# Two joints between stages of a two-layer attention kernel: other PSUM banks for the last coupling layer, side pieces at other pairs, and a norm chain cut in three

**Trace summary.** One profiled execution on the slowest core, in us unless ns is written; L12 is line 12 of the kernel. 1 busy time (PEld: TensorE's weight loads), 2 busy tenths in 40 slices (PEclk: granted clock), 3 DMA queues, 4 the chain that ended last, 5 costly groups with the idle time before them and its releaser, 6 DMA issues.

```text
span 879.4 us, 21895 instructions
## 1 busy us (share of the span) xinstructions
PE 786.2 (89%) x9238; PEld 302.1 (34%) x9238; DVE 419.0 (48%) x884; ACT 827.2 (94%) x921; POOL 225.6 (26%) x272
## 2 busy tenths in 40 slices
PE   4769999899999999999999999997988988978976
PEld 2322434234343434433343433222332323323322
DVE  7731275464657662677537588996021121131132
ACT  7769999999999999999999996769999999999996
POOL 5401120121212041111303021203234334334333
PEclk9969999999999999999999999997999999999999
DMA  7892020110210300203000016100202113022000
GB/s 189 288 285 49 2 78 2 39 40 2 78 46 6 126 2 14 90 25 111 16 3 25 26 44 207 42 25 1 70 9 89 40 52 89 15 75 90 13 1 25
DMA packets 31947, 53.42 MB, mean 61 GB/s; under 512 B 5481, under 2 KB 16361, under 8 KB 31849
## 3 DMA queue, kind: packets, MB, share of 16 engines
q1 hardware_dynamic: 31848, 52.01, 18.8%
HBM read 31.29 MB, written 20.71 MB: 59 GB/s over the span
## 4 chain that ended last, share of the span: by engine, by line
PE 71%; ACT 18%; DVE 7%; issue 4%; DMA 0%; SPq 0%; DVEq 0%; ACTq 0%
PE c_ps L1182 27%; PE c_ps L1165 13%; ACT c_ring L1874 12%; PE c_ps L112 10%; PE c_ps L2027 8%; PE c_ps L2066 8%; ACT c_ring L959 3%; PE c_ps L1592 1%; DVE early L1537 1%; DVE c_th L463 1%; PE c_ps L1607 1%; ACT xs L1881 1%; PE c_ps L1599 1%; ACT c_ring L1395 1%; DVE y L1540 1%
## 5 line engine op out<-in xcount | busy, mean ns | idle before, releaser
L959 ACT ACTIVATE c_ring<-c_ps 128x1024 f32<-128x1024 f32 x512 | 473.7, 1032 | 7.3 <-PE c_ps L1165 7.0
L1182 PE MATMUL c_ps<-c_ring,vt 128*18 128x256 f32 (+1 forms) x3072 | 272.3, 457 | 0.0
L1874 ACT ACTIVATE c_ring<-c_ps 128x1024 f32<-128x1024 f32 x288 | 267.9, 1070 | 2.4 <-PE c_ps L2027 2.0
L2066 PE MATMUL c_ps<-c_ring,vt 128*18 128x384 f32 (+3 forms) x1672 | 152.7, 467 | 2.4 <-issue 0.9
L1165 PE MATMUL c_ps<-q_st,k_st 32*128 32x512 f32 x1024 | 131.4, 501 | 25.5 <-ACT c_ring L959 20.5
L1899 POOL TENSOR_SCALAR_AFFINE_SELECT c_ring<-c_ring 128x512 f32<-128x512 f32 x128 | 84.3, 677 | 182.3 <-ACT c_ring L1874 182.3
L1182 PEld LDWEIGHTS c_ps<-c_ring,vt 128*18 128x18 f32 x3072 | 64.9, 97 | 143.0 <-issue 103.1
L2027 PE MATMUL c_ps<-q_st,k_st 32*128 32x512 f32 (+3 forms) x768 | 80.0, 418 | 35.1 <-ACT c_ring L1874 31.9
L1165 PEld LDWEIGHTS c_ps<-q_st,k_st 32*128 32x128 f32 x1024 | 50.5, 183 | 142.1 <-ACT c_ring L959 132.8
L980 POOL TENSOR_TENSOR early<-early 128x512 f32<-128x512 f32 x32 | 38.4, 1201 | 176.3 <-DVE early L1103 176.3
L2027 PEld LDWEIGHTS c_ps<-q_st,k_st 32*128 32x128 f32 x768 | 39.8, 186 | 106.3 <-ACT c_ring L1874 94.4
(11 more groups left out here) (242 smaller groups left out, 774.3 us busy)
## 6 DMA issues: line engine op xcount, KB each, us to landing
q_st<-q_hl SPq DMA_DIRECT2D x48, 256.0 KB
k_st<-k_hl SPq DMA_DIRECT2D x48, 256.0 KB
q_hl<-parts SPq DMA_DIRECT2D x10, 512.0 KB, 4.1
k_hl<-parts SPq DMA_DIRECT2D x10, 512.0 KB, 4.3
q_hl<-c_ring SPq DMA_DIRECT2D x4, 512.0 KB, 3.8
k_hl<-c_ring SPq DMA_DIRECT2D x4, 512.0 KB, 4.6
out_dram<-x SPq DMA_DIRECT2D x7, 256.0 KB, 3.7
x<-in_L_attn_x_dram SPq DMA_DIRECT2D x3, 512.0 KB, 5.8
```

The costliest lines, as they stand in the source:

```text
L959: nc.scalar.activation(probs[t % RING][:, 2 * pair:2 * pair + 2, :], scores[unit % SLOTS][:, :, :], ACT.Exp).then_inc(expd, 1)
L1182: ins = nc.tensor.matmul(o_ps[32 * h:32 * h + 2 * W9, c0:c1], vt[b % 2][:, kt, gp, h, W9 * gs:W9 * gs + 2 * W9], probs[t % RING][:, h, c0: ...
L1874: nc.scalar.activation(probs[t % RING][:, first:first + 2, :], scores[unit % SLOTS][:, :, :], ACT.Exp).then_inc(expd, 1)
L2066: ins = nc.tensor.matmul(o_ps[32 * h:32 * h + 2 * W9, q0:q0 + w], vt[b % 2][:, kt, gp, h, W9 * gs:W9 * gs + 2 * W9], probs[t % RING][:, h, ...
```

**Starting point.**

- time, median of 3 (lowest to highest): 882.53 us (880.74 to 882.54)
- the profiled execution's own time: 881.24 us
- span of its profile: 879.4 us
- ScalarE busy (ACT): 827.2 us, 94%
- TensorE busy (PE): 786.2 us, 89%
- VectorE busy (DVE): 419.0 us, 48%
- GpSimd busy (POOL): 225.6 us, 26%
- first attention's exponentials (L959): 512, busy 473.7 us, idle before them 7.3 us
- second attention's exponentials (L1874): 288, busy 267.9 us, idle before them 2.4 us
- mean granted TensorE clock: 0.985

**Computes.**

```python
xn = _layernorm(x)
s = _L0_attn_ref(xn, ...)        # 16 heads of 8 channels, plain softmax attention, out projection, residual
g = _silu(_L0_ffn_ref(xn, ...))  # relu^2 FFN, then 5 spiking steps
x = x + s * g
xn = _layernorm(x)
s = _L1_attn_ref(xn, ...)        # causal attention with a slope term per head, out projection
g = _silu(_L1_ffn_ref(xn, ...))  # below
x = x + s * g

def _L1_ffn_ref(x, ...):
    gf = _global_net(x.mean(axis=1, keepdims=True), ...)
    out = x
    for _ in range(NUM_CYCLES):                      # 3
        tf = _coupling_net(out, ...)                 # gelu, gelu, gelu, sigmoid; 128 -> 128 -> 64 -> 32 -> 1
        combined = 0.7 * gf + 0.3 * tf
        coupling = BASE_COUPLING + adaptive_range * (combined - 0.5) * 2.0
        out = out + coupling * _twist(out)
    return out
```

**Change tried.** Three things change. In the second joint, the last layer of the last coupling round writes `pa` in place of `pb`, so that its tanh read `pa`; the second attention's slots are numbered so that slot 0 is in `pb` and slots 1 and 2 are the two halves of `pa`, and each slot's first unit waits for what frees its own banks (the last round's third gelu, first tanh, second tanh). The memset of `o_ps` on VectorE comes before the last round's first twist, where it stood between the last two. The first step's scores are issued in two halves, with a side piece between them. Second, the side pieces of the second attention stand at other pairs: the "v" piece of one half at pair 0, whole, in place of pairs 10 and 11; "mix" of the batch before at 3 and 4 in place of 4 and 5; "z" at 7 to 10 in place of 6 to 9; the tanh and gates that follow them move by a step or two. Third, the layer norm chain at the end of each batch of the first attention (half 0) is dealt out over three pairs with six links each, in place of two with nine.

```diff
@@ first attention, DVE
                     for k in range(HALF_NORM_OPS):
-                        if r == at + k // 9:
+                        if r == at + k // (9 if hf else 6):
@@ middle
+    def narrow(n):
+
+        return pa if n == ROUNDS - 1 else ps[n % 2]
+
...
-            nc.scalar.activation(t, ps[z][:, 2 * k:2 * k + 2, :], ACT.Tanh, bias=half_b[:, 0:1],
+            nc.scalar.activation(t, narrow(n)[:, 2 * k:2 * k + 2, :], ACT.Tanh, bias=half_b[:, 0:1],
                                  scale=0.5).then_inc(squashed[z], 1)
@@ middle, DVE
         room["dve_branch"](dve)
+        dve.wait_ge(*room["freed"][0])
+        nc.vector.memset(room["o_ps"], 0.0).then_inc(room["o_clear"], 1)
         twist(ROUNDS - 1, 0)
-        dve.wait_ge(*room["drained"])
-        nc.vector.memset(room["o_ps"], 0.0).then_inc(room["o_clear"], 1)
         twist(ROUNDS - 1, 1)
@@ middle, PE, last_layer
+            if n == ROUNDS - 1:
+                pe.wait_ge(squashed[1 - z], squash_count(n - 1, "t1"))
             for q in range(4):
                 rows = slice(H2 * q, H2 * q + H2)
-                ins = nc.tensor.matmul(ps[z][:, q, :], w4_all[rows, :], h3[rows, :], start=True, stop=True,
+                ins = nc.tensor.matmul(narrow(n)[:, q, :], w4_all[rows, :], h3[rows, :], start=True, stop=True,
                                        tile_position=(H2 * q, 0))
...
         last_layer(ROUNDS - 1)
-        pe.wait_ge(squashed[0], squash_count(ROUNDS - 2, "t1"))
...
-    room["freed"] = [(squashed[1], squash_count(ROUNDS - 1, f"t{k}")) for k in range(2)]
+    room["freed"] = [(squashed[1], squash_count(ROUNDS - 1, name)) for name in ("g3", "t0", "t1")]
@@ second_fills
+        if b == 0:
+            fill("v", B - 1, 0, 0)
         if 0 < b < B:
-            fill("mix", b - 1, 1, 4, 5)
+            fill("mix", b - 1, 1, 3, 4)
         if b < B:
-            fill("z", b, 0, 6, 7)
-            fill("z", b, 1, 8, 9)
+            fill("z", b, 0, 7, 8)
+            fill("z", b, 1, 9, 10)
         if b == 0:
-            fill("v", B - 1, 0, 10, 11)
-            fill("v", B - 1, 1, 12, 13)
+            fill("v", B - 1, 1, 13, 14)
         if b < B:
             fill("mix", b, 0, 15, 16)
@@ second_attention
-    TANH_AT = (17, 21)
-    GATE_AT = (10, 12)
+    TANH_AT = (19, 23)
+    GATE_AT = (10, 13)
...
-    scores, o_ps, side = room["scores"], room["o_ps"], room["side"]
+    o_ps, side = room["o_ps"], room["side"]
+    scores = [room["scores"][n] for n in (2, 0, 1)]
@@ second_attention, PE, score (now score(t, places=range(G)))
                 if unit >= SLOTS:
                     pe.wait_ge(expd, unit - SLOTS + 1)
-                elif unit == SLOTS - 1:
-                    pe.wait_ge(*room["freed"][0])
+                elif 2 * (unit % 2) in places:
+                    pe.wait_ge(*room["freed"][unit])
...
-                for place, i in enumerate(order):
+                for place in places:
+                    i = order[place]
...
             elif kind == "v":
-                pe.wait_ge(*room["freed"][1])
...
-            if even < S:
+            if pair == 0:
+                score(0, (0, 1))
+                for one in pieces_at(pair):
+                    piece_of(*one)
+                score(0, (2, 3))
+            elif even < S:
                 score(even)
```

More of the change, by code:

```diff
@@ L2002, in pe_part, with score @@
     def pe_part(pe):
-        def score(t):
+        def score(t, places=range(G)):
             b, r = divmod(t, PER1)
@@ L2030, in score @@
                         ins.then_inc(scored, 1)
-            if ends_capped:
+            if ends_capped and G - 1 in places:
                 cap(len(pieces) - 1).then_inc(scored, 1)
@@ L2096, in pe_part @@
                 product(even - 1 - LAG1, 1)
-            for one in pieces_at(pair):
+            for one in pieces_at(pair) if pair > 0 else ():
                 piece_of(*one)
```

**Effect.** Change in run time: -0.29%.

The changed kernel took 879.2 us (median of 8, 877.47 to 880.24) beside 882.51 us for the kernel before (median of 8, 880.74 to 882.76). The ratio is 0.9971, with a 95% interval of 0.9963 to 0.998; it is taken over all executions, and the quotient of the two medians alone is 0.9962. Timed once more on another chip the ratio was 0.9962 (0.995 to 0.9974), 879.16 beside 882.42 us. The profiled execution took 879.83 us and spans 878.0 us.

A forecast was written before the change was run, and what follows sets the result against it. The prediction took ScalarE's exponentials to bound the kernel where the change acts. It summed 1.7 (second attention) + 0.4 (second joint) + 0.6 (first joint) = 2.7 us off 882.5, forecasting 879.8 us, range 878.0 to 882.0.

The forecast's parts named there:

- second joint: Between first and second attention: the moved piece fills part of TensorE's 2.63 us idle time; 0.4 us taken.
- second attention: Gaps between ScalarE's exponentials in batches 0 to 3: closing them counted as 1.9 us, taken as 1.7.
- The step that a gap of g costs g + 0.1 us: ScalarE's exponentials: starts 0.92 us apart, each lasting about 1.02, so a gap shown costs about 0.1 us more.
- The mechanism of the gaps: Second attention: exponential 22 waits behind pair 5's side piece, 24 behind a quarter product drawn forward; about 0.56 us a batch.
- the new pairs open no gaps of their own: Second attention: the side pieces' new pairs put full-width blocks beside them; no size of its own.
- first joint: Ahead of VectorE's evacuation, three fewer chain links free about 0.6 us; ScalarE's 0.52 us wait costs 0.62; 0.6 taken.
- the same work in total: First joint: nothing else on VectorE grows, given with the 0.6 us taken there.
- even odds: Second joint: whether TensorE's clock holds after the moved piece fills idle time was called even; 0.4 us taken.
- The slower ending: Second joint's 32 matmuls at half clock delay the second exponential some 1.5 us, new pairs open gaps: 884.5 us; slower 0.06.

**Why the prediction was right, and where a term was off.**

The forecast was 879.8 us (range 878.0 to 882.0) against 882.5, faster, by 1.7 us in the second attention, 0.4 in the second joint and 0.6 in the first. The time measured was 879.2 us (ratio 0.9971, 0.9963 to 0.998), and the direction and the range held. That the number came within 0.6 us is in part luck: the stages of the trace show 2.1 of the 2.7 us forecast, and the rest of the measured gain is seen in none of them.

**The main cause is the places of the side pieces in the second attention.** They closed seven gaps of 0.15 to 0.22 us in ScalarE's row of exponentials. In the kernel before, TensorE came late there with the scores because side pieces, and quarters of products issued early for their sake, stood ahead of them. With the side pieces alone moved, the stretch from the ninth exponential to the end of the last took 262.69 us, with the whole change 262.65, before 264.28: 1.6 us, where 1.7 were forecast. The step that a gap of g costs g + 0.1 us, since exponentials start 0.92 us apart and last 1.02, fits the trace before: across the seven gaps they start 1.17 to 1.26 us apart. By that step the seven, which show 1.3 us, cost 2.0; the forecast counted 1.9 and took 1.7 without a reason. What it left out is that closing a gap does not give back all of it: at the same seven places exponentials still start 0.95 to 1.02 us apart after the change, so that each place gave 0.22 to 0.25 us and not its whole cost. That 1.7 lies so near 1.6 is luck.

**The mechanism of the gaps was right.** It was that one exponential of a batch waits behind a side piece and the next late one behind a quarter of a product, issued early because the pair has a piece. TensorE's timeline before, at the end of pair 5 and in pair 6 of the second batch:

```profile
685.81 0.84 PE L2066 MATMUL c_ps<-c_ring,vt 128*18 128x384 f32 x8
686.47 0.62 PE L112 MATMUL c_ps<-wo_x,on 128*32 128x128 f32 x16
687.02 0.50 PE L2027 MATMUL c_ps<-q_st,k_st 32*128 32x256 f32 x6
...
687.91 1.27 PE L2066 MATMUL c_ps<-c_ring,vt 128*18 128x512 f32 x16
689.12 0.50 PE L2027 MATMUL c_ps<-q_st,k_st 32*128 32x512 f32 x4
```

And after:

```profile
685.33 1.05 PE L2074 MATMUL c_ps<-c_ring,vt 128*18 128x512 f32 x8
686.32 0.50 PE L2035 MATMUL c_ps<-q_st,k_st 32*128 32x256 f32 x6
...
687.21 1.05 PE L2074 MATMUL c_ps<-c_ring,vt 128*18 128x512 f32 x8
688.19 0.51 PE L2035 MATMUL c_ps<-q_st,k_st 32*128 32x512 f32 x4
```

Before, three quarters of a product (0.84 us) and a side piece (0.62) stood ahead of the scores at 687.02, and their exponential came 0.20 us late; after, one whole product (1.05) stands there. Ahead of the scores at 689.12 stood a product with a quarter of the next one, 1.27 us, and after, 1.05. With that quarter alone left in its later place the gap at this second place went in all four batches and the one at the first stayed at 0.21 us, for 0.91 of the 1.6 us. The first place is shown less directly: no run moved its piece alone, but batch 0 has no piece there, and before the change it has no gap there either. That the new pairs open no gaps of their own also held.

**The first joint was right in its mechanism and a little small.** The forecast was that three links of the norm chain fewer ahead of VectorE's evacuation of k would free 0.6 us. From the evacuation of q to that of k it took 5.27 us before and 4.66 after. With the chain alone in three parts the 0.52 us gap before the last two exponentials went, which is the 0.62 us forecast as 0.6, and the stage up to the first Gelu was 0.91 us shorter in all. The 0.3 us more were missed: the same cut also puts VectorE's evacuation of v1 earlier (before, it began 9.62 us after the evacuation of q, at 528.22 us; after, 8.64 us behind it, at 527.99), and TensorE's last side piece and the first matmuls of the middle stage wait for it, so that the Gelu waited 1.32 in place of 1.63 us. Of the 0.91 us 0.09 was lost again before the first exponential; 0.8 remain. VectorE had the same work in total, as was said, but its order let TensorE go on sooner.

**The second joint was the mis-sized term.** The moved piece did fill TensorE's idle time (2.63 to 1.25 us), and the granted clock was 1.00 to about 600 us in place of 597; but it then fell to 0.50, and the 0.70 us gap before the ninth exponential stayed to the hundredth. The forecast gave even odds that it would hold, and took 0.4 us. Measured were 0.18 us, in the first eight exponentials (8.52 against 8.70 us to the ninth). Even these are not shown to be the change's. A kernel with the old banks and only a quarter product moved, far behind this place, also took 8.52 us. The eight traces without filler part by the clock and not by the banks: where it fell between 0.9 us before the first exponential and 0.1 us behind it, the first eight took 8.69 or 8.70 us (four kernels, all with the old banks), and where it fell 1.5 to 2.6 us behind, 8.52 (the old banks once, the new ones three times). With a late fall the second step's first scores take 0.50 in place of 0.80 us. By the times, the banks and slots alone gave 1.0008 (0.9999 to 1.0017), and chain and side pieces without them 879.21 us beside 879.16 for the whole. In the traces the banks are worth 0.2 us at most, and by the times nothing that could be measured.

The slower ending that the forecast named, the 32 matmuls of the moved piece at half clock between the first two score units, did not come: they ran at full clock, in 1.08 us, and no exponential ahead of the ninth waited 0.15 us.

The Trainium skill, "TensorE: Matmul & The Clock Gate", Part 1, says that the same kernel spends differing numbers of matmuls at the low clock from run to run. The trace agrees: the same joint code began its half clock at 597 us in one trace and near 600 in another. For the gate that it describes there the page has two levels, 1.2 and 2.4 GHz, and none between; the stretches here read 1.00 or 0.50, and a value between only where a change lies inside the stretch.

**What the forecast left out is the end of the program.** With the side pieces moved, the last stretch was 0.3 to 0.5 us longer in all five traces (8.8 to 9.0 us), and in none of the four without (8.5 us). In each of the five the last four matmuls took 0.98 to 1.23 us in place of the 0.71 of the kernel before, as the clock fell to half before they ended; without the moved pieces it fell after them. Why it falls sooner is not settled, nor whether it does in the executions without a trace: the instructions of that stretch are the same.

**What stays open is 0.5 to 1.3 us of the measured gain.** The stages sum to 0.8 + 0.2 + 1.6 - 0.5 = 2.1 us. The two timings gave 2.6 us (1.8 to 3.3) and 3.4 us (2.3 to 4.4) by their ratios. On the chip where the parts were timed singly they gave 0.9993, 0.999 and 1.0008, whose product, 0.9991, is a smaller gain than any timing of the whole showed.

The traces say where such differences can sit. The 14th exponential of the first attention starts at 67.2 to 68.8 us in the nine traces, with no order by kernel, and no edit touches what runs before it. From there to the end of the span it is 812.2 us before, 810.0 and 810.1 in the two traces of the whole change, 811.7 with the chain alone (with its stray gap of 0.34 us), 811.0 with the side pieces alone and 811.9 with banks and slots alone. The parts so save 0.5, 1.2 and 0.2 us, 1.9 in sum, where the whole saves 2.1: they add up, and nothing here shows them helping one another. The start of the program alone carries a spread of 1.6 us, and the kernel before has times near 881 and near 882.5 us on each chip; whether that spread holds the missing 0.5 to 1.3 us can't be told, since only one execution of each timing has a trace.

**What to carry to other kernels.**

Where one engine runs without a break in equal steps, look for gaps much shorter than a step that repeat in every batch: each costs what it shows and the overlap on top (0.1 us here), though closing it may give back less (1.6 of 2.0 us here), and they often come from a helper piece that shares a pair with a short, many-part block. Move the piece to a pair of full blocks before touching the block itself, and look also at what is drawn forward for its sake: here quarter products made four of the seven gaps. To value changes of a tenth of a per cent, cut the traces at fixed instructions and compare stages; times of whole runs didn't tell them apart here.

**What the runs showed of the hardware.**

- Three groups of filler matmuls (0.63 us each at full clock) in the idle time of the joint did not keep TensorE's clock up: it fell at about 601 us, where it fell at about 600 without them, a difference no larger than that between two traces of unchanged code (597 and near 600). Once it had fallen, a group took 1.06 us, and a gap of 0.36 us stood behind it.
- A tiny VectorE operation can take six times its length beside GpSimd: the first link of the chain behind the evacuation of k, 128x4 elements, took 1.01 us where its neighbours took 0.17, and ended with GpSimd's multiplication:

```profile
525.63 1.42 POOL L988 TENSOR_TENSOR c_th<-parts 128x512 bf16<-128x512 f32 x1 [3.24 <-DVE parts L1135]
...
526.07 1.01 DVE L246 TENSOR_SCALAR a_root<-a_var 128x4 int32<-128x4 int32 x1
...
527.11 0.17 DVE L248 TENSOR_SCALAR a_root<-a_root 128x4 int32<-128x4 int32 x1
```

  Before, another link stood in that place (L253) and took 1.00 us. The Trainium skill, "SBUF — State Buffer", "SBUF: two separate sides", describes an SBUF port pair that VectorE and GpSimd share, among others where a VectorE operation has two SBUF inputs and the GpSimd one reads SBUF; the one that comes second is blocked for the other's whole instruction. The trace before agrees for its link, which has two inputs. The link above has one, ends at 527.08 us and GpSimd at 527.05, so it too behaves as if blocked; no run shows why. Not every short operation pays: eight of the chain's statistics (L781) began beside the same GpSimd line and took their usual 0.28 us. Moving links saved or cost nothing in this respect here: another link came to stand there and paid the same.
